# Edge sort of a four-layer graph network: VectorE's one-hot groups placed between the passes that work out places, and another split of the tiles between TensorE and GpSimd

**Trace summary.** One profiled execution on the slowest core, in us unless ns is written; L12 is line 12 of the kernel. 1 busy time (PEld: TensorE's weight loads), 2 busy tenths in 40 slices (PEclk: granted clock), 3 DMA queues, 4 the chain that ended last, 5 costly groups with the idle time before them and its releaser, 6 DMA issues. The chain is left out here.

```text
span 1422.6 us, 21598 instructions
## 1 busy us (share of the span) xinstructions
PE 1292.7 (91%) x6407; PEld 761.0 (53%) x6417; DVE 1061.4 (75%) x1932; ACT 747.2 (53%) x1946; POOL 777.9 (55%) x808
## 2 busy tenths in 40 slices
PE   4878899899997989999695999999999999985998
PEld 2444677444444559999662444444444444452443
DVE  8987788582107379999633999999999999974033
ACT  1334455100000369898553888888888888850100
POOL 0484899167750023620155888888888888810000
PEclk9999999999998889999896999999999999997999
DMA  8725970200000300050026445444444545301001
GB/s 244 80 66 140 62 25 2 53 11 16 17 12 0 119 6 7 10 88 1 8 79 208 157 145 158 149 153 154 151 156 144 159 144 165 109 1 67 0 18 42
DMA packets 101907, 118.24 MB, mean 83 GB/s; under 512 B 51738, under 2 KB 84186, under 8 KB 101794
## 3 DMA queue, kind: packets, MB, share of 16 engines
q1 hardware_dynamic: 83905, 45.24, 17.4%
q0 software_dynamic: 17888, 71.60, 16.0%
HBM read 96.23 MB, written 11.80 MB: 76 GB/s over the span
## 5 line engine op out<-in xcount | busy, mean ns | idle before, releaser
L688 POOL DMA_INDIRECT records<-recs,place_i x136 | 139.4, 1025 | 130.5 <-POOLq L936 55.2
L1536 POOL DMA_INDIRECT far<-far_rows,far_node x150 | 167.3, 1115 | 45.4 <-issue 25.3
L1682 ACT ACTIVATE far<-far,recs 128x128 f32<-128x128 f32 x450 | 138.6, 387 | 0.0
L1112 PE MATMUL sum_ps<-wx,early_weights 128*128 128x65 f32 x1024 | 124.5, 276 | 0.0
L1112 PEld LDWEIGHTS sum_ps<-wx,early_weights 128*128 128x128 f32 x1024 | 121.4, 195 | 0.6
L500 POOL TENSOR_SCALAR hot_i<-iota_row,il 128x128 f32<-128x128 bf16 x125 | 108.0, 881 | 21.8 <-DVE il L520 19.5
L810 PE MATMUL gcn_ps<-pair,hs 128*128 128x512 f32 x256 | 112.0, 600 | 3.2 <-DVE hs L885 3.2
L1671 ACT ACTIVATE pair<-f_ps,recs 128x256 f32<-128x256 f32 x150 | 72.2, 482 | 57.6 <-PE s_ps L1615 57.6
L1581 PE MATMUL near_ps<-near_parts,hot_t 128*128 x450 | 90.1, 339 | 13.4 <-DVE hot_t L1709 13.4
L577 PE MATMUL built_ps<-hot_i,hot_j 128*128 128x256 f32 x400 | 96.1, 384 | 1.6 <-ACT hot_i L511 1.6
L1565 POOL TENSOR_TENSOR messages<-far,pair 128x768 f32<-128x768 f32 x50 | 90.9, 1818 | 10.7 <-DVE pair L1739 10.7
(11 more groups left out here) (339 smaller groups left out, 3116.6 us busy)
## 6 DMA issues: line engine op xcount, KB each, us to landing
places<-local_rows SPq DMA_DIRECT2D x75, 64.0 KB, 3.8
pair<-zeros SPq DMA_DIRECT2D x1, 4352.0 KB, 19.2
s_all<-s_rows SPq DMA_DIRECT2D x8, 512.0 KB, 6.9
records<-empty_record SPq DMA_DIRECT2D x1, 2925.0 KB, 52.8
far<-far_rows,far_node POOLq DMA_INDIRECT x150, 4.6
recs<-in_edge_attr SPq DMA_DIRECT2D x1, 2176.0 KB, 25.4
records<-recs,place_i POOLq DMA_INDIRECT x136, 2.2
w_gcn<-in_L_gnn_W_gcn SPq DMA_DIRECT2D x2, 1024.0 KB, 8.7
```

The costliest lines, as they stand in the source:

```text
L688: c.nc.gpsimd.indirect_dma_start(c.rows[:, :], bass.IndirectOffsetOnAxis(ap=c.place_i[:, t:t + 1], axis=0), c.recs[:, t, :], None).then_in ...
L1112: last = nc.tensor.matmul(sum_ps[b % 2][:, h // 4, at:at + DH + 1], prob_t[:, n % PS, k, :], wx[:, k, h, :], start=(k == 0), stop=(k == NB ...
L1536: nc.gpsimd.indirect_dma_start(far[:, u % UNROLL, k, :], None, c.far[:, :], bass.IndirectOffsetOnAxis(ap=far_node[:, t:t + 1], axis=0)) \
L1682: last = nc.scalar.activation(far[:, r, k, m * MUL:(m + 1) * MUL], far[:, r, k, (4 + m) * MUL:(5 + m) * MUL], ACT.Copy, scale=c.recs[:, u ...
```

**Old kernel.**

| engine in the sort, 0 to 140 us | instructions | busy us |
|---|---|---|
| TensorE, one-hot matmuls (L436) | 176 records, 8 to a group | 63.9 |
| GpSimd, scatters (L277) | 48 | 59.3 |
| VectorE, one-hots (L349 and L353) | 22 and 88 | 15.1 and 28.5 |
| VectorE, the costly steps of the passes (L331, L333, L334) | 4 each | 9.6, 9.7 and 16.3 |

**Task.**

```python
edge_index = jnp.stack([src, dst])
A = jnp.zeros((num_nodes, num_nodes), dtype=edge_weights.dtype)
A = A.at[edge_index[0], edge_index[1]].add(edge_weights)      # 1024 x 1024
deg = jnp.sum(A, axis=1)
dinv = jnp.where(deg > 0, deg ** (-0.5), 0.0)
A_norm = dinv[:, None] * A * dinv[None, :]
...
x = _layernorm(x + _L0_gnn_ref(x, edge_weight, ..., edge_index), axis=-1)
x = _layernorm(x + _L1_gnn_ref(x, edge_index, ...), axis=-1)
x = _layernorm(x + _L2_gnn_ref(x, edge_attr_4, edge_attr_32, edge_index, ...), axis=-1)
x = _layernorm(x + _L3_gnn_ref(x, ..., edge_index), axis=-1)
```

**Modification.**

`BY_PE` goes from (6, 5, 6, 5) to (5, 4, 6, 6): TensorE takes 21 groups instead of 22 and GpSimd 52 tiles instead of 48, by quarters 16, 16, 12 and 8 instead of 12, 12, 12 and 12. `digits` now makes groups between its steps: after the shift, after the multiplication, and at its end. The matmul for the tiles' keys comes one group earlier, counted from the third quarter.

```diff
--- before.py
+++ after.py
@@ -200,7 +200,7 @@
         digit_i, whole, part = digit_i.bitcast(I32), whole.bitcast(I32), part.bitcast(I32)
         record = c.recs[:, 0:TE, :]
         QUARTERS = (0, 36, 68, 104, TE)
-        BY_PE = (6, 5, 6, 5)
+        BY_PE = (5, 4, 6, 6)
         groups = [QUARTERS[n] // DG + g for n in range(4) for g in range(BY_PE[n])]
         ready = [sum(BY_PE[0:n]) for n in range(5)]
         sent = [range(QUARTERS[n] + BY_PE[n] * DG, QUARTERS[n + 1]) for n in range(4)]
@@ -326,22 +326,6 @@
                 last.then_inc(tiles_counted, 1)
                 dve.wait_ge(tiles_counted, 1)
 
-                def digits(n):
-                    at, size = slice(QUARTERS[n], QUARTERS[n + 1]), QUARTERS[n + 1] - QUARTERS[n]
-                    chain(nc.vector.tensor_tensor(upto[:, :, at], upto[:, :, at],
-                                                  shift[:].unsqueeze(2).to_broadcast([P, KEYS, size]), ALU.add))
-                    chain(nc.vector.tensor_tensor(upto[:, :, at], upto[:, :, at], in_key[:, :, at], ALU.mult))
-                    nc.vector.tensor_reduce(place[:, at], upto[:, :, at].rearrange("p k t -> p t k"), AX, ALU.add) \
-                        .then_inc(placed, 1)
-                    dve.wait_ge(placed, n + 1)
-                    chain(nc.vector.tensor_copy(whole[:, at], place[:, at]))
-                    chain(nc.vector.tensor_single_scalar(part[:, at], whole[:, at], 7, op=ALU.arith_shift_right))
-                    chain(nc.vector.tensor_copy(high[:, at], part[:, at]))
-                    chain(nc.vector.tensor_single_scalar(part[:, at], whole[:, at], P - 1, op=ALU.bitwise_and))
-                    chain(nc.vector.tensor_copy(low[:, at], part[:, at]))
-                    nc.vector.scalar_tensor_tensor(spot[:, at], low[:, at], float(T2), high[:, at], ALU.mult, ALU.add) \
-                        .then_inc(spots_made, 1)
-
                 def hot(n):
                     t = groups[n] * DG
                     if n >= HR:
@@ -354,22 +338,41 @@
                                                 high[:, t + k:t + k + 1], code[:, t + k:t + k + 1],
                                                 ALU.is_equal, ALU.mult).then_inc(hot_ready, 1)
 
-                digits(0)
-                for n in range(HR):
-                    hot(n)
-                digits(1)
-                for n in range(HR, ready[1] + 1):
-                    hot(n)
-                digits(2)
-                for n in range(ready[1] + 1, ready[2] + 1):
-                    hot(n)
-                digits(3)
+                made = [0]
+
+                def hots(some):
+                    for n in range(made[0], made[0] + some):
+                        hot(n)
+                    made[0] += some
+
+                def digits(n, between):
+                    at, size = slice(QUARTERS[n], QUARTERS[n + 1]), QUARTERS[n + 1] - QUARTERS[n]
+                    chain(nc.vector.tensor_tensor(upto[:, :, at], upto[:, :, at],
+                                                  shift[:].unsqueeze(2).to_broadcast([P, KEYS, size]), ALU.add))
+                    hots(between[0])
+                    chain(nc.vector.tensor_tensor(upto[:, :, at], upto[:, :, at], in_key[:, :, at], ALU.mult))
+                    hots(between[1])
+                    nc.vector.tensor_reduce(place[:, at], upto[:, :, at].rearrange("p k t -> p t k"), AX, ALU.add) \
+                        .then_inc(placed, 1)
+                    dve.wait_ge(placed, n + 1)
+                    chain(nc.vector.tensor_copy(whole[:, at], place[:, at]))
+                    chain(nc.vector.tensor_single_scalar(part[:, at], whole[:, at], 7, op=ALU.arith_shift_right))
+                    chain(nc.vector.tensor_copy(high[:, at], part[:, at]))
+                    chain(nc.vector.tensor_single_scalar(part[:, at], whole[:, at], P - 1, op=ALU.bitwise_and))
+                    chain(nc.vector.tensor_copy(low[:, at], part[:, at]))
+                    nc.vector.scalar_tensor_tensor(spot[:, at], low[:, at], float(T2), high[:, at], ALU.mult, ALU.add) \
+                        .then_inc(spots_made, 1)
+                    hots(between[2])
+
+                digits(0, (0, 0, 2))
+                digits(1, (1, 1, 2))
                 chain(nc.vector.tensor_tensor(own_end[:], c.ident[0:KEYS, 0:KEYS], tile_end[0:KEYS, :], ALU.mult))
                 chain(nc.vector.tensor_reduce(end_of_key[:], own_end[:], AX, ALU.add))
                 nc.vector.tensor_scalar(past[:], c.iota_tile[0:KEYS, :], end_of_key[:, 0:1], None, ALU.is_ge) \
                     .then_inc(past_ready, 1)
-                for n in range(ready[2] + 1, len(groups) - 2):
-                    hot(n)
+                digits(2, (1, 1, 2))
+                digits(3, (2, 2, 0))
+                hots(len(groups) - 2 - made[0])
                 dve.wait_ge(keys_ready, 1)
                 keyed, _, _ = chained(dve, key_step)
                 keyed(nc.vector.tensor_scalar(c.key_of_tile[:], keys_ps[:], float(KEYS - 1), None, ALU.min))
@@ -382,8 +385,7 @@
                     keyed(nc.vector.scalar_tensor_tensor(slots_f[:], slots_f[:], float(WIN), ahead[:, :, r], ALU.mult,
                                                          ALU.add))
                 keyed(nc.vector.tensor_copy(c.slots[:], slots_f[:]))
-                for n in range(len(groups) - 2, len(groups)):
-                    hot(n)
+                hots(2)
                 for l in range(LAYERS):
                     dve.wait_ge(bias_made, l + 1)
                     nc.vector.tensor_tensor(c.bias[:, l, :], w_ps[l][:], c.b_mlp[:, l, :], ALU.add).then_inc(bias_out, 1)
@@ -436,7 +438,7 @@
                         last = nc.tensor.matmul(perm_ps[:], hot_low[:, n % HR, k, :], hot_high[:, n % HR, k, :, :],
                                                 start=False, stop=False)
                     last.then_inc(hot_used, 1)
-                    if n == ready[2] + 1:
+                    if n == ready[2]:
                         pe.wait_ge(past_ready, 1)
                         nc.tensor.matmul(keys_ps[:], c.ones[0:KEYS, :], past[:], start=True, stop=True) \
                             .then_inc(keys_ready, 1)
```

**After the run.** The edit saved 0.58% of the run time.

The changed kernel takes 1417.83 us (median, 1415.86 to 1422.65); the kernel before took 1426.68 us beside it (1421.92 to 1429.8). The ratio is 0.9942, with a 95% interval of 0.9924 to 0.996: about 8.3 us faster, where 3.9 us were forecast. The profiled execution took 1416.37 us, with a span of 1414.5 us and a mean granted TensorE clock of 0.965 (before: 0.958).

A forecast was written before the change was run, and what follows sets the result against it. Two paths bound the sort, TensorE's ending last before and GpSimd's after; their meeting moves from 140.7 to about 136.8 us, and later stages shift with it. That 3.9 us saving gives 1425.9 us, range 1424.0 to 1428.4.

The forecast's parts named there:

- the last of the sum: Stages behind the sort: they shift with the addition of the halves, so its 3.9 us carry through to the kernel's time.
- The sort's own term: End of the sort: the two halves meet at about 136.8 us instead of 140.7, 3.9 us less.
- TensorE's path: TensorE's half of the sort: 7 groups left at 2.7 us, up to 2 us more, ending at 133 to 136 us.
- the ring of three buffers: VectorE's groups in the sort: ring full until TensorE starts at 63.62 us, stalling VectorE about 5 us.
- GpSimd's path: Scattered half of the sort: four more scatters, 5.1 us; load requested at 134.3, landing at 136.6 us, ending last.
- The strongest way to no gain: Sort's last groups: scattered pauses slow three or four by about 2 us each; meeting near 140.5, time near 1429.5 us.

**Why the direction was right and the size was wrong.**

**The main cause.** The kernel is about 8.3 us faster. One part is the sort. VectorE makes TensorE's one-hot groups between the steps of its passes, so when its last pass ends, seven groups are left instead of ten, and it adds the two halves of the sorted edges at 137.7 us instead of 140.7. That is 3.0 us between the two profiled executions; but matmuls for the weights ahead of the sort, in unchanged code, had taken 1.7 us longer in the changed kernel's execution, and at an equal start the sort gives 4.7 to 4.9 us. It comes in the main from the new order of VectorE's work. The order alone, with the old split, put the addition at 138.2 us and the time at 0.9942 of before; the new split alone left it at 140.8 us and the time at 1.0004.

The other part is not work saved: 5.1 us between the profiled executions, or about 3.5 of the 8.3 us if the sort is counted at an equal start. The later stages, in unchanged code, ran longer with TensorE's granted clock at 2.4 GHz instead of 1.2: 0.94 to 1.00 in the first adjacency product, 0.85 to 0.91 at the start of the attention, 0.65 to 0.71 at the head of the edge loop. These stages were 1.7, 1.6 and 2.1 us shorter; the adjacency build was 1.2 us longer, and all else 0.9 us shorter.

**The step that failed** is the last of the sum: that the following stages shift with the addition, microsecond for microsecond. It took their length as fixed. It is not: from the addition to the end the profiled execution of the kernel before needed 1281.9 us and that of the changed kernel 1276.8. Over ten executions of this kernel and its variants, all with the same work in that stretch, it was 1276.0 to 1284.1 us, and the three shortest are the three in which TensorE was busy for the shortest time (1179.8 to 1182.7 us, against 1185.7 to 1189.0). Delays made of empty operations cost other amounts than their length: 1.5 and 3.9 us put into the changed kernel cost 5.8 and 3.3 us by the medians, and 0.8 and 2.4 us put into the kernel before cost 2.7 us and nothing, by the ratios. In the traces the clock rose after fewer or more of a stage's matmuls: six matmuls at the head of the edge loop's third block took 2.10 us in the kernel before and 1.15 us in the changed one, after the same two slow blocks.

That the new order makes the later stages fast for good is refuted by the delay of 1.5 us: it took the kernel to 1423.6 us, where its own length would have given some 1419. What fixes the moment of the rise stays open. One forecast by the moment at which the stages begin, that the kernel before with 0.8 us of delay would take 1422 us, failed against 1428.5 us; the length of the rest ahead of a stage does not decide it alone, since after the same 3.2 us the first adjacency product began at a granted clock of 0.64 in one kernel and 1.00 in the other. The spread of one kernel's executions, 1418.2 to 1427.5 us for the changed kernel with 3.9 us of delay, is as wide as the whole gain. So the gain behind the sort is measured, but nothing to build on.

The sum had a second weakness: it started from 1429.69 us, the median of three executions of the kernel before. Over seven it took 1426.68, so 3.0 of the 8.1 us between forecast and measured time were there at the start. The sort's own term, 3.9 us, lies between the 3.0 of the profiled executions and the 4.7 to 4.9 of an equal start.

The Trainium skill, "TensorE: Matmul & The Clock Gate", section "What's actually happening", says that the lower clock is the default, that activity lifts it, and that the same kernel shows different numbers of slow matmuls from run to run. The traces agree on the first two (six matmuls took 2.10 us after a rest of 10 us, 1.15 us later), and the executions of one kernel from 1418.2 to 1427.5 us agree with the third. If that variation were all, a delay should cost its own length on average; the kernel before took 1428.5 us with 0.8 us of delay and 1423.1 with 2.4, which does not look so.

**TensorE's path was sized well.** Forecast: a stall of VectorE of about 5 us at the ring of three buffers, the fourth pass's end near 112.7 us, 7 groups behind it, TensorE's end at 133 to 136 us. Measured: 6.72 us, 114.7 us, 7 groups (56 records in 19.04 us), 135.5 us. From its first group to its last TensorE needed 70.2 us instead of 76.8. What pays most is the number of groups left when VectorE has finished its passes: seven in the changed kernel, ten before. With the split alone eleven were left, the first after a pause of 5.93 us took 5.67 us instead of 2.7, and from the first group to the last it was 75.2 us.

**GpSimd's path came out near for the wrong reason.** The forecast added 5.1 us for four scatters and put the request of the load at 134.3 us; it came at 135.2, and the data 1.1 us later than forecast. But the order alone, with four scatters fewer, requested it at 135.7 us. In the changed kernel the request follows the end of the fourth pass by 20.4 us, before by 20.5: the clearing of 4352 KB that is started there fills the DMA engines at 250 to 290 GB/s until about 134 us. Beside it a scatter lands about 7 us after its start instead of 2.1, and the last one about a microsecond behind the clearing's end. With the split alone the fourth pass and the clearing ended 10 us earlier, and the request came 1.1 us after the last scatter. So VectorE's stall of 6.72 us, which delays the fourth pass, also delays the load that now ends the sort. This is read from four traces, and the kernels with added delays agree (20.3 to 20.8 us); no run moved the clearing alone. The Trainium skill, "DMA: Bandwidth & Descriptors", section "Queues, rings and completion order", says that a completion is signalled only after every earlier write of that DMA engine, across its queues. These traces agree with it (7.5 us to landing beside the clearing, 2.1 without), but two queues that only share the DMA engines could look the same, and no run here tells the two apart.

**The strongest way to no gain did not come.** It was that scattered pauses would leave TensorE slow for several of the last groups. The granted clock between the first and the last group was 0.98 instead of 0.91: one pause of 4.64 us and four under 2 us cost less than two of over 6 us.

**What to carry to other kernels.**

Where one engine both prepares the work of a second and does steps that only it can do, count what the second still has to do when the last step ends: putting its work between the steps paid; giving it one group less behind the same steps did not show in the time. Before you add work to a queue that looks idle, look for a large transfer that starts at the same moment, since a small transfer's completion can come behind it. And expect a saving of a few microseconds to be doubled or eaten by stages that begin with TensorE at its lower clock; test a gain larger than the trace explains by adding a short delay, and before comparing one moment of two traces see whether unchanged code ahead of it took equally long in both.

**What the runs showed of the hardware that was not expected.**

An indirect scatter takes three times as long beside certain steps of VectorE. The timeline of the changed kernel, VectorE's rows and then GpSimd's:

```profile
97.55 2.27 DVE L350 TENSOR_TENSOR pair<-pair,shift 128x2048 f32<-128x2048 f32 x1
...
103.53 2.28 DVE L353 TENSOR_TENSOR pair<-pair,in_key 128x2048 f32<-128x2048 f32 x1
...
109.50 3.85 DVE L355 TENSOR_REDUCE pair<-pair 128x32 f32<-128x2048 f32 x1
...
97.87 2.80 POOL L277 DMA_INDIRECT sorted_pairs<-pairs,spot  x1 [0.30 <-issue]
...
103.56 3.09 POOL L277 DMA_INDIRECT sorted_pairs<-pairs,spot  x1 [0.30 <-issue]
...
110.81 0.96 POOL L277 DMA_INDIRECT sorted_pairs<-pairs,spot  x1 [0.30 <-issue]
```

Beside these additions and multiplications of two SBUF operands a scatter takes 2.80 and 3.09 us and ends 0.8 us behind them; beside the reduction that runs from 109.50 to 113.35 us it takes 0.96 us. The Trainium skill, "SBUF — State Buffer", section "Who interferes with whom", says that such an operation of two SBUF inputs contends with GpSimd's reads, and infers that it does not hold up the making of descriptors; the first agrees with these rows, the second does not fit these scatters: they land 3.9 and 4.2 us after their start instead of 2.1. Their instruction also reads the places from SBUF, and no run here tells that reading from the making of descriptors.

A delay of 0.8 us that cost 2.7 us, and one of 2.4 us that cost nothing, were not expected either.
